# Another run-length table for the order of ten streams in a fused attention and recurrent block

## The diff under test

The string ORDER is replaced by another one. Each word is a stream and a count of steps taken from it (`m2`: two steps of stream m; `02`: two of tail 0; `43`: three of tail 4). Every stream keeps its own order and its own number of steps; only the merging differs, and with it the PSUM bank that each small product gets.

```diff
--- before.py
+++ after.py
@@ -159,19 +159,19 @@
     return [({"-": "post", "2": "pair"}.get(who, "unit"), n, b) for n, who in (TAIL_V if b in PE_V else TAIL)]
 
 
-ORDER = ("k6 v k s k2 v s k m2 v s m8 k m4 v m4 s x m4 x2 m x m x2 m x3 m2 k x m2 v m3 x m x m2 x2 m x m x m x2 m2 x m "
-         "x2 m x m x m x2 m s m x2 m k m2 0 k x m s x s x m v m3 x3 m x2 m x m2 x m x m2 x m x s m x m v m3 x m x m x "
-         "m 1 m x2 m2 k x2 m2 x m x m x3 0 m2 x k m k x k m2 0 x m2 x m x m x m2 0 x m x m x 0 x2 m3 s x m x 0 m2 x k "
-         "m x m 0 k m k2 m 02 m2 0 m 0 x m k m x m k 0 x m2 x s x 02 m2 s x2 m x3 0 m x m x2 m2 x2 0 m 02 x2 v 0 m x2 "
-         "m2 x 0 m x2 m x m 0 m v 0 m2 0 x2 m2 x2 03 x 0 s m x2 0 x m 0 m2 0 x m 0 m 0 v x m2 02 m3 1 m2 0 m 0 1 x2 m "
-         "1 x v 1 x4 1 0 m 02 1 m2 0 s 0 1 s x m 0 1 0 x m x 1 0 m 0 1 m 02 1 0 1 m 1 m 1 0 m2 0 12 m 0 x m v 1 x4 1 x "
-         "s x 0 m 03 m2 1 x 1 0 m x 0 m 0 x 0 x 12 m 1 0 1 x m x 12 0 1 0 m2 1 m 1 0 1 m 1 m x m 12 m3 0 m 1 x m2 x m2 "
-         "1 0 x3 1 m 1 m x 1 s 1 x 1 x v 0 m x3 13 m x 0 x2 1 m x3 2 x4 0 x4 m 1 m x m x m2 x 2 x m2 1 22 1 m 2 1 m x "
-         "2 1 m2 23 m2 1 2 12 2 m x m 12 2 m 2 x m 12 x 22 12 x 2 x m x 1 x2 2 x m 1 2 x 1 m x2 m 2 x 1 m 2 1 2 x 1 2 "
-         "x 2 m x4 24 m2 1 2 m 1 2 m 2 x 24 x2 1 x15 2 x6 2 x4 3 x 3 x 2 x2 2 x 3 x 3 2 32 2 x2 4 x9 2 x 3 x3 3 x 22 x "
-         "3 x 22 4 23 3 42 32 42 2 4 3 2 3 2 3 42 3 2 3 22 4 33 43 34 42 33 43 3 2 3 4 34 42 3 2 4 34 43 3 4 32 22 4 "
-         "32 4 3 43 3 2 33 43 2 3 4 3 43 2 4 2 32 4 3 22 4 32 44 3 43 32 2 42 32 4 3 44 22 3 4 2 3 4 3 43 3 42 3 4 3 "
-         "43 3 42")
+ORDER = ("k6 v k s k v k2 m3 s2 v m v m8 v m4 s m3 x m5 x m x2 m2 k x2 m2 x2 m x m k x m x m x m x m x m x m2 x 0 x2 "
+         "m2 x m2 x2 m s x m2 x s m x m x m2 x2 m x m v m2 x m x m x m2 x m x s m x m x m2 x m x m x2 m2 x2 m2 k x m x "
+         "m x m x m x m x2 m x m x s m2 v m2 x2 m2 1 x3 m 0 m k m2 k3 x m2 0 x k x m2 x2 m x3 m2 0 k m2 x2 0 v 0 m x m "
+         "x2 s 0 m x m x 0 m2 0 m2 0 m 0 x m2 k2 m x 0 m2 0 k x2 m x 0 m2 x3 s m2 x2 m 0 s x m k 0 m k v x2 m3 x 0 x m "
+         "x m x2 m 0 x2 m2 x2 m2 0 m x 02 x m x m 0 x 0 x m3 03 x m x m x 02 x m 0 m 03 m v s 0 m x 1 m2 x m 12 m 02 x "
+         "m2 12 0 v x 0 x 0 1 0 x m 0 1 x m s m 1 0 m 0 x m 0 1 0 m 1 0 m 02 1 m 0 1 x 1 x 0 m x m 1 0 m 1 02 x 1 x 0 "
+         "x2 v m x2 s x 0 1 m2 0 1 m x 1 m 0 x 1 m 0 1 x m 1 0 m2 1 02 12 m x s x 1 m 1 0 1 0 12 0 m 1 x 1 m 0 12 m 1 "
+         "x m2 x2 m2 x m x m x2 12 m x m 12 x2 m 1 0 v 12 x m x 1 x s x 1 x5 2 x m2 x 0 m 1 0 m x 0 x m x m x2 m x m2 "
+         "12 2 m x2 m 2 m 2 1 x2 22 m 1 2 m2 x 12 22 1 22 1 m 1 22 1 2 x m x m x 2 1 m 1 x2 2 m x2 m 22 m x 1 m 2 1 x "
+         "2 x3 2 m 2 1 x 1 2 1 m 22 m2 2 x3 1 m 2 x 22 m x 2 x 24 x4 1 x 22 x4 2 1 x4 23 x 1 x6 2 1 3 x2 2 x3 3 x7 3 4 "
+         "x7 3 x6 2 x 3 x 3 x 2 x2 3 2 4 2 3 2 3 42 2 4 3 2 34 4 3 4 22 4 2 32 4 22 3 2 3 4 2 3 4 3 4 32 4 3 22 32 4 3 "
+         "4 3 2 3 4 2 35 42 3 2 4 3 2 44 32 42 33 4 3 42 32 43 3 4 32 42 32 4 3 4 3 43 3 42 2 3 2 3 42 3 42 3 43 2 3 4 "
+         "3 4 32 4 3 42 2 42 3 22 3 43 3 42 3 43 32 43 3 42")
 
 
 def schedule():
```

## The program it belongs to

```python
# layer 0, for each batch element
h  = concat([ctx, x])                       # 512 + 256 rows
q  = x @ q_w + q_b
kv = h @ kv_w + kv_b                        # 16 heads of 16
attn = softmax(where(mask, q @ k.T / 16, -inf))
y = attn @ v @ out_w + out_b + x
y = gelu(rmsnorm(y, w) @ mlp_w1 + b1) @ mlp_w2 + b2 + x
# layer 1, for each batch element
xa = ln(y); sx = shift(xa) - xa
xxx = tanh((xa + sx * maa_x) @ maa_w1) @ maa_w2       # five mixes
r, k, v, g, w = products of xa + sx * (maa_stack + xxx)
for t in range(256):                        # scan over tokens
    a = k[t] (outer) v[t]
    o[t] = r[t] @ (u * a + s);  s = a + w[t] * s
y1 = y + groupnorm(o) * g @ Wo.T
out = y1 + sigmoid(xr @ Wfr.T) * (relu(xk @ Wfk.T)**2 @ Wfv.T)
```

## Where the time went without the edit

| | value |
|---|---|
| times of the kernel | 487.87 us and 1004.84 us (median 746.36 us) |
| profiled execution, its own time | 489.43 us |
| its span | 487.6 us |
| mean granted TensorE clock | 0.947 |
| PE busy | 429.8 us, 88% |
| DVE busy | 333.0 us, 68% |
| ACT busy | 222.7 us, 46% |
| POOL busy | 109.1 us, 22% |

### One profiled run, no edit

One profiled execution on the slowest core, in us unless ns is written; L12 is line 12 of the kernel. 1 busy time (PEld: TensorE's weight loads), 2 busy tenths in 40 slices (PEclk: granted clock), 3 DMA queues, 4 the chain that ended last, 5 costly groups with the idle time before them and its releaser, 6 DMA issues. The chain is left out here.

```text
span 487.6 us, 8377 instructions
## 1 busy us (share of the span) xinstructions
PE 429.8 (88%) x3132; PEld 280.8 (58%) x3132; DVE 333.0 (68%) x695; ACT 222.7 (46%) x454; POOL 109.1 (22%) x125
## 2 busy tenths in 40 slices
PE   4866499997999999999999999898999989888466
PEld 2634144543558655657756563686776768677354
DVE  1245457686764567589998799856845665599984
ACT  1330156555556464457074456354538733322222
POOL 8310010203201200313311322412015341015120
PEclk9976589999999999999999999999999998799799
DMA  7799624544333802805004612000080000000001
GB/s 277 258 268 350 219 88 121 143 135 147 130 98 127 230 3 73 188 2 132 3 0 122 139 33 80 2 0 1 28 189 24 4 0 1 0 2 1 0 1 44
DMA packets 24175, 44.65 MB, mean 92 GB/s; under 512 B 2468, under 2 KB 18500, under 8 KB 22984
## 3 DMA queue, kind: packets, MB, share of 16 engines
q1 hardware_dynamic: 23144, 42.58, 30.2%
q10 hardware_dynamic: 992, 1.54, 1.0%
HBM read 29.53 MB, written 14.42 MB: 90 GB/s over the span
## 5 line engine op out<-in xcount | busy, mean ns | idle before, releaser
L1086 DVE TENSOR_REDUCE mx<-pMX 128x1 f32<-128x512 f32 (+1 forms) x192 | 124.8, 684 | 47.7 <-PE pMX L548 47.3
L803 ACT ACTIVATE probs<-pST 128x512 f32<-128x512 f32 x192 | 104.8, 596 | 67.8 <-PE pST L563 66.6
L548 PE MATMUL pMX<-Kst,Qst 97*128 97x512 bf16 (+1 forms) x256 | 71.8, 346 | 7.6 <-DVE mx L1086 5.2
L563 PE MATMUL pST<-Qst,Kst 99*128 99x256 bf16 (+1 forms) x480 | 64.8, 257 | 7.8 <-DMA Qst<-mT 5.4
L585 PE MATMUL pO<-probs,Vn 128*32 128x256 f32 (+1 forms) x960 | 62.2, 350 | 0.4 <-ACT oTs L814 0.4
L563 PEld LDWEIGHTS pST<-Qst,Kst 99*128 99x128 bf16 x480 | 36.8, 99 | 36.2 <-ACT probs L803 16.5
L548 PEld LDWEIGHTS pMX<-Kst,Qst 97*128 97x128 bf16 x256 | 22.1, 100 | 47.9 <-DVE mx L1086 26.9
L610 PE MATMUL pW<-hT,Wkq 128*128 128x256 f32 (+1 forms) x96 | 34.9, 512 | 10.7 <-DMA Wkq<-w_kq 7.2
L1043 DVE TENSOR_TENSOR_SCAN A<-four,COL,A 128x256 f32<-128x256 f32 (+1 forms) x64 | 41.9, 714 | 0.0
L1221 DVE SCALAR_TENSOR_TENSOR A<-pW,COL,A 128x256 f32<-128x256 f32 (+1 forms) x24 | 13.0, 570 | 35.2 <-ACT A L852 24.3
L938 POOL TENSOR_TENSOR A<-A 128x1024 bf16<-128x1024 f32 x8 | 17.0, 2127 | 86.3 <-ACT A L820 86.3
(11 more groups left out here) (146 smaller groups left out, 636.9 us busy)
## 6 DMA issues: line engine op xcount, KB each, us to landing
Kst<-k_stack SPq DMA_DIRECT2D x16, 576.0 KB
A<-v_rows SPq DMA_DIRECT2D x6, 1024.0 KB, 9.1
k_stack<-A SPq DMA_DIRECT2D x8, 576.0 KB, 3.1
k_stack<-A SPq DMA_DIRECT2D x8, 384.0 KB, 2.9
Qst<-q_stack SPq DMA_DIRECT2D x16, 192.0 KB
hT<-hT SPq DMA_DIRECT2D x3, 768.0 KB, 4.8
q_stack<-A SPq DMA_DIRECT2D x16, 128.0 KB, 3.1
Wsq<-w_sq SPq DMA_DIRECT2D x1, 2048.0 KB, 16.3
```

Of the source, the lines that this page charges most:

```text
L548: last = mm(pMX[n % 2][:, at:at + hi - lo], Qst[s][0:R_MASK + 1, h, qt * P:(qt + 1) * P], Kst[s][0:R_MASK + 1, h, lo:hi], start=True, stop ...
L563: last = mm(into[:, k * n_q:(k + 1) * n_q], Kst[s][0:R_LO + 1, h, nt * P:(nt + 1) * P], Qst[s][0:R_LO + 1, h, t0:t0 + n_q], start=True, st ...
L803: act_fn(probs[n % UNITS_P][:], pST[n % ST_BANKS][:], ACT.Exp, scale=1.0 / DH)\
L1086: v.tensor_reduce(dst, src, AX.X, ALU.max).then_inc(max_done, 1)
```

## A guess before measuring

The prediction took TensorE to bound the kernel nearly everywhere; 488 us less 2 us in the middle and 2 us at the end gave 484 us, with 472 to 497 us holding it 8 times in 10.

## On the chip

Run time went down by 3.3%.

| | before | after |
|---|---|---|
| median time | 489.58 us (10 executions, that of 1004.84 us among them) | 473.1 us (11 executions) |
| ratio | | 0.9672, 95% interval 0.9638 to 0.9707 |
| profiled execution, its span | 487.6 us | 469.5 us |
| mean granted TensorE clock | 0.947 | 0.964 |
| PE busy | 429.8 us | 419.6 us |

The kernel became 3.3% faster. The execution of 1004.84 us stayed the only one of its kind and is not part of the comparison. The same 8377 instructions run; DVE (VectorE) and ACT (ScalarE) are busy for as long as before to within 3 us, and PE (TensorE) for 10 us less.

What follows compares the result with a forecast made beforehand.

Steps and rivals of the forecast that it cites:

- The middle gives 2 us: Between opening and end: VectorE's load spreads more evenly under a PE idle 1 to 3 us per 50; 2 us less.
- The opening stays: From 25 to 50 us, with the DMA engines full: both tables open alike, so nothing changes there.
- The end should keep its form, 2 us less: From 425 us: one dependent chain stays; 2 us less, a fifth of PE's 9.12 us idle from 450 to 470.
- The count of steps left at the last exp step: At the last exp step, the new table has tail 2 about a step further, tail 3 about three behind.
- Long waits for one of the three PSUM banks, as the way to 500 us: Small products waiting for tail-held banks stall PE: some five more 5.1 us waits, about 500 us; slower by over 2%: 0.18.

## Review

### Why the prediction missed the size of the gain

The prediction said 484 us, 1% less: 2 us from the middle and 2 us from the end, with no change over 2% as the likeliest outcome (0.57) and a range of 472 to 497 us. Measured were 473.1 us, 3.3% less, just inside the lower end of that range.

- **Main cause.** The same instructions run, but TensorE waits less for VectorE and ScalarE between 104 and 430 us of the old trace, and is at 1.2 GHz (half clock) for less time. Of the 18 us by which the two traces differ, about 6 were won from 100 to 150 us, about 7 from 400 to 430 us, some 6 in small waits in between, and 1.7 us were lost again behind 430 us. With only the order up to the last exp steps taken over from the new table, the kernel went from 489.0 to 477.2 us (ratio 0.9765); with only the order of the rest taken over, from 488.2 to 484.0 us (0.992); the product is 0.969, the whole change 0.967. Over 25 executions of the kernel before and 12 of the one after, the mean span fell from 487.2 to 471.5 us, and span times (1 - granted clock) from 23.7 to 18.2 us. So by this estimate at most 5.5 of the 15.7 us go with the clock, and 10 us or more with waits. It is an upper bound, since a part of the clock's change lies in the opening (0.69 to 0.83 from 25 to 50 us), where no time was won. That fewer waits are the cause is read from the traces; the runs show which parts of the order carry the gain, and two runs that took away single waits showed 0.9981 (0.9939 to 1.0023) and 0.9949 (0.9905 to 0.9993).
- **"The middle gives 2 us": this step failed.** From 250 to 300 us TensorE was busy for 48.89 of 50 us, and the prediction concluded that no order could take more than about 1 us out of such a stretch. For that stretch it was right: the new order does the same work in about 49.3 us, 0.7 us less. But the stretch was taken to stand for the middle, whose term was set at 2 us, and the middle gave about 12. From 100 to 150 us TensorE was busy for 47.07 us at a mean clock of 0.97, with one wait of 2.34 us and 3.4 us at half clock behind it, and about 6 us were won there. From 200 to 250 and from 300 to 350 us it idled for 2.4 and 3.5 us, and about 2.2 us were won in each. What TensorE loses at half clock behind a wait stood in no term of the sum. The small waits, up to 1 us each, for VectorE's row maxima and ScalarE's exponentials fell from 25.3 to 15.8 us between 127 and 390 us; that they are the largest part of what was won there is read from the two traces and was not isolated by a run.
- **"The opening stays": right.** Both traces had done the same 60 us of work at 104.3 and 103.9 us, and with the old order kept for the first 135 steps the kernel still took 475.6 us (four executions, ratio 0.9782, 0.9697 to 0.9868), which leaves room for a part of the gain there.
- **"The end should keep its form, 2 us less": the form was right, the size not.** With the new order only there, the kernel gained 4.2 us. The two traces differ by 7.5 us from 390 to 430 us of the old one and by -1.7 us behind that. The prediction looked for the gain in the idle time from 450 to 470 us; that is one dependent chain, and its wait of 5.1 us was 5.5 us afterwards. The gain came just ahead of it, in a stretch whose row the prediction did not use (400 to 425 us: busy for 21.01 of 25 us, clock 0.80). Two waits of 1.9 and 1.6 us had been followed by half clock there: the mean clock from 385 to 430 us was 0.89, and 1.00 in the matching stretch after. In three other traces with the old order at that place only the second of them was, so this cost varies too. Moving just two products there behind other work gave 0.9949 (0.9905 to 0.9993), a part of it. The count of steps left at the last exp step was off by a step (tail 2 is two further, tail 3 two behind), which changes nothing.
- **Long waits for one of the three PSUM banks, as the way to 500 us: they did not come.** The longest wait for such a bank found in the new trace is 0.8 us (a product of tail 3 at 426 us, behind VectorE's reading of a mix of tail 4); the longer ones were for the inputs of products. A new wait did come up where the two tables were joined after 211 steps (1.80 us, then a clock of 0.57 over 4 us), and that kernel took 488.6 us, no gain at all: an order is good as a whole, and half of it can cost what it brought.
- **What stays open.** The old trace lost 6.4 us against the new one from 104 to 144 us, much of it at one collision of VectorE and GpSimd (two VectorE instructions of 0.17 us took 0.93 and 2.05 us, up to the end of GpSimd's, and TensorE waited 2.34 us for them). With the collision taken away by moving one step, the trace won 4.1 us there, but the median only about 1 us (0.9981, 0.9939 to 1.0023). Both other traces with the old order at that place showed the collision too, with a wait of TensorE of 1.65 us and half clock behind it in one, and of 1.3 us at full clock in the other, so its cost varies.

### What to carry to other kernels

Do not let the fullest stretch stand for the rest: read idle time and granted clock of every stretch, and price a wait with the half clock that may follow it. To find where a change won, count an engine's work by the distance at which its instructions follow each other when nothing is in the way, and lay the two traces beside each other by work done. What the count leaves over in a stretch is not room that an order can win: of 7 us left over from 250 to 300 us the new order took 0.7. In a merged order, look at each product with little between it and the VectorE or ScalarE step that feeds it or frees its buffer; several waits of half a microsecond can add up to as much as one long one. Test a new order by joining it with the old one at two or three places, and expect the joint itself to make a wait (1.80 and 1.70 us in two of the four joined kernels here).

### What the runs showed of the hardware

- **GpSimd held VectorE up on tiny instructions.** A VectorE `tensor_scalar` of 128x8 elements (row maxima to bfloat16) took 2.05 us instead of 0.17 when GpSimd's subtraction of 128x1024 ran; the instruction ahead of it had taken 0.93 us instead of 0.17, up to the end of GpSimd's addition before. Another execution with the same order at this place, with GpSimd 1.8 us earlier, lost it all at the instruction ahead: 1.73 us instead of 0.16, ending with GpSimd's subtraction. The Trainium skill describes this ("SBUF — State Buffer", section "Who interferes with whom"): a VectorE instruction with two SBUF inputs, and a `tensor_scalar` that runs in a 2-port mode, contend with a GpSimd instruction that reads SBUF, and for the second the page says that whichever comes first holds the ports for its whole length and blocks the other. The traces agree for both kinds, as far as they tell: each blocked instruction ended within 0.04 us of GpSimd's; in which mode this `tensor_scalar` ran no row shows. Here these blocks of two instructions of 0.17 us made TensorE stand 2.34 us. From the kernel with two products moved:

```profile
114.59 1.73 DVE L1202 TENSOR_TENSOR mx<-mx 128x8 f32<-128x8 f32 x1
...
116.35 0.17 DVE L1206 TENSOR_SCALAR mhl<-mx 128x8 bf16<-128x8 f32 x1
```

```profile
114.16 2.13 POOL L938 TENSOR_TENSOR A<-A 128x1024 bf16<-128x1024 f32 x1
```

- **A wait of about 2 us was mostly paid nearly twice.** The kernel before, around the wait of 2.34 us:

```profile
115.00:119.00 4.00, 1.66 (x17) 0.79 (x10) 3.26 (x4) 1.75 (x4) 3.10 (x2) 1.00 0.03 9
119.50:123.00 3.50, 3.50 (x6) 1.43 (x5) 0.21 (x1) 1.46 (x3) 0.00 (x0) 0.54 0.08 22
```

TensorE then worked without a break from 119.5 to 123 us, at a mean clock of 0.54, so mostly at 1.2 GHz. In another execution of the same order at this place the wait was 1.3 us, and the clock from 98 to 124 us was 1.00. Between 100 and 430 us the eight traces hold eleven waits of TensorE of 1.6 to 2.4 us. Behind eight of them it went to 1.2 GHz within 2.5 us, for 3.4 or 6.8 us; behind the other three (1.70, 1.88 and 1.88 us) the clock stayed at 1.00. A wait of 1.12 us, at the same product in three traces, was followed by half clock in two of them and not in the third; one of the two, with the new table up to the last exp steps, behind the wait's end at 327 us:

```profile
328.70:335.50 6.80, 6.80 (x55) 4.54 (x54) 4.22 (x8) 2.64 (x6) 0.19 (x1) 0.50 0.00 0
```

So such stretches come in some executions and not in others. The executions of the kernel before spread over 12 us, with mean granted clocks from 0.938 to 0.972.
